# Turning a tile's rows directly behind the scatter, and projecting last, in the output stage of an expert layer

**Profiler page.** One profiled execution on the slowest core, in us unless ns is written; L12 is line 12 of the kernel. 1 busy time (PEld: TensorE's weight loads), 2 busy tenths in 40 slices (PEclk: granted clock), 3 DMA queues, 4 the chain that ended last, 5 costly groups with the idle time before them and its releaser, 6 DMA issues. The chain is left out here.

```text
span 1780.6 us, 58339 instructions
## 1 busy us (share of the span) xinstructions
PE 1570.2 (88%) x22095; PEld 1254.0 (70%) x22095; DVE 1350.0 (76%) x2826; ACT 1152.6 (65%) x2775; POOL 1232.9 (69%) x1235
## 2 busy tenths in 40 slices
PE   4899999999999999999999999689999778887883
PEld 3777777777777777777777777489999754444441
DVE  2578778877877877887887787758775449798998
ACT  3677777777777777777777776323334257777773
POOL 1576777677677677777767777567887347877665
PEclk9899999999999999999999999799999999999998
DMA  6122223222232223322232211364565245787777
GB/s 221 47 99 91 91 97 101 93 91 91 98 102 91 91 91 102 99 91 91 94 101 97 91 38 38 118 229 131 157 201 148 67 105 166 204 215 198 209 220 186
DMA packets 82020, 217.72 MB, mean 122 GB/s; under 512 B 13136, under 2 KB 14544, under 8 KB 72784
## 3 DMA queue, kind: packets, MB, share of 16 engines
q1 hardware_dynamic: 71504, 180.42, 33.3%
q0 software_dynamic: 10240, 33.56, 6.5%
HBM read 146.82 MB, written 67.11 MB: 120 GB/s over the span
## 5 line engine op out<-in xcount | busy, mean ns | idle before, releaser
L315 POOL TENSOR_TENSOR rec_hn<-rec_hn,rec_out_w 128x512 f32<-128x512 f32 x128 | 199.6, 1559 | 180.4 <-DVE rec_hn L741 180.4
L293 POOL TENSOR_TENSOR rec_hrs<-rec_harg,rec_minus_half 128x8 f32<-128x8 f32 x128 | 253.8, 1983 | 10.0
L1005 PE MATMUL exp_q_ps<-exp_wqkv,exp_rows_t 128*128 128x192 f32 x1024 | 177.6, 327 | 0.0
L707 DVE TENSOR_TENSOR rec_c<-rec_s_ps,rec_d 128x512 f32<-128x512 f32 x256 | 164.7, 685 | 16.9 <-PE rec_s_ps L423 16.6
L539 ACT ACTIVATE rec_d<-rec_l_ps 128x512 f32<-128x512 f32 x256 | 150.4, 588 | 41.5 <-PE rec_l_ps L447 41.1
L1336 POOL TENSOR_TENSOR out_x_half<-out_x_half,ln_b 128x512 f32<-128x512 f32 x104 | 132.4, 1279 | 61.3 <-DVE out_z L1512 60.7
L956 POOL DMA_INDIRECT exp_x_rows<-x_scratch,rowid x128 | 135.7, 1060 | 45.9 <-issue 25.5
L1005 PEld LDWEIGHTS exp_q_ps<-exp_wqkv,exp_rows_t 128*128 128x128 f32 x1024 | 166.0, 191 | 0.3 <-ACT exp_rows_t L1065 0.3
L761 DVE TENSOR_TENSOR rec_x_ring<-rec_x_ring,rec_hn 128x512 f32<-128x512 f32 x128 | 88.6, 693 | 100.2 <-POOL rec_hn L315 99.8
L1065 ACT ACTIVATE exp_rows_t<-exp_t_ps 128x512 f32<-128x512 f32 x128 | 69.4, 594 | 139.1 <-PE exp_t_ps L993 139.0
L467 PE MATMUL rec_o_ps<-rec_v_one,rec_c 128*64 128x65 f32 x4096 | 151.9, 226 | 7.7 <-DVE rec_c L707 7.6
(11 more groups left out here) (217 smaller groups left out, 4444.5 us busy)
## 6 DMA issues: line engine op xcount, KB each, us to landing
rec_x_ring<-in_x SPq DMA_DIRECT2D x128, 256.0 KB, 2.9
rec_ctx_ring<-in_ctx SPq DMA_DIRECT2D x128, 256.0 KB, 3.0
x_scratch<-rec_x_ring SPq DMA_DIRECT2D x128, 256.0 KB, 2.0
out_x_half<-x_scratch SPq DMA_DIRECT2D x104, 256.0 KB, 4.9
out<-out_x_half SPq DMA_DIRECT2D x104, 256.0 KB, 4.7
exp_wqkv<-in_wqkv SPq DMA_DIRECT2D x4, 1536.0 KB, 9.0
v_all<-x_scratch SPq DMA_DIRECT2D x24, 256.0 KB, 5.1
out<-v_all SPq DMA_DIRECT2D x24, 256.0 KB, 4.4
```

Of the source, the lines that this page charges most:

```text
L293: nc.gpsimd.tensor_tensor(hrs[:, G % 2], harg[:, G % 2], mhalf[:], ALU.pow).then_inc(hrs_done, 1)
L315: nc.gpsimd.tensor_tensor(h, h, w8[:], ALU.mult).then_inc(hw_done, 1)
L707: vec.tensor_tensor(cmat[e][:].rearrange("p k s -> p (k s)"), s_ps[e][:], dmat[e][:].rearrange("p k s -> p (k s)"), ALU.mult).then_inc(c_d ...
L1005: mm = nc.tensor.matmul(q_ps[m % 2][:, i * W3:(i + 1) * W3], gt[m % 2][:, i, k, :], w[:, h, k, :], start=(k == 0), stop=(k == KC - 1))
```

**Starting point.**

| what | before |
|---|---|
| median of three runs | 1779.18 us (1779.01 to 1783.75) |
| the profiled execution: time, span | 1782.55 us, 1780.6 us |
| 1630 to 1680 us, busy of 50 us: PE, DVE, ACT, POOL | 40.81, 45.84, 38.84, 35.75 us |
| same stretch: granted TensorE clock, DMA share | 1.00, 0.78 |
| ACT waits for PE's projection, 1360 us to the end | 43.8 us, 60 times |
| PE's rows wait for ACT's eviction of rows | 34.3 us, 44 times |
| DVE's add waits for PE's scatter | 32.5 us, 32 times |
| DVE's finish waits for POOL's reciprocal root | 13.1 us, 5 times |

**Computes.**

```python
x = x + xattn(layernorm(x), ctx)          # gated recurrence, 32 x 512 rows of 512
t = h = transpose(layernorm(x))           # the expert layer; 16 heads, each takes its top rows
av = einsum('hbij,hbjd->hbid', p, v)
ao = einsum('hbid,hde->hbie', av, Wo) + bo
outs = zeros_like(t).at[b_ids, tok].add(ao)
y = t + outs
yn = (y - mu) * rsqrt(var + 1e-05) * ln_g + ln_b
x = x + transpose(yn)
```

**Patch.** In PE's loop `rows(T + 2)` moves ahead of `project`, directly behind `scatter(T)`. In ACT's loop `put_projection` moves behind `put_rows(T + 2)` and `square(T - 1)`. No instruction is added or taken away, and buffers and semaphore values stay as they are.

```diff
@@ ACT's loop
         for T in range(-LEAD, TILES + 1):
-            if T % 2 == 0 and T + LEAD < 2 * PIECES and (T + LEAD >= 16 or (T + LEAD) % 4 == 0):
-                put_projection((T + LEAD) // 2)
             if 0 <= T + 2 < TILES:
                 put_rows(T + 2)
             if T > 0:
                 square(T - 1)
+            if T % 2 == 0 and T + LEAD < 2 * PIECES and (T + LEAD >= 16 or (T + LEAD) % 4 == 0):
+                put_projection((T + LEAD) // 2)
             if T >= 0 and T % 32 in (0, 4, 8, 12) and T // 32 + 1 < NC:
                 put_sums(4 * (T // 32 + 1) + T % 32 // 4)
@@ PE's loop
             if T >= 0:
                 scatter(T)
+            if 0 <= T + 2 < TILES:
+                rows(T + 2)
             if T % 2 == 0 and T + LEAD < 2 * PIECES:
                 project((T + LEAD) // 2)
-            if 0 <= T + 2 < TILES:
-                rows(T + 2)
             if T >= 0 and T % 32 in (0, 4, 8, 12) and T // 32 + 1 < NC:
                 sums_by_head(4 * (T // 32 + 1) + T % 32 // 4)
```

**Outcome.** The kernel now needs 1.1% less time.

The changed kernel takes 1758.95 us (median of four runs, 1758.59 to 1765.91), the kernel before 1780.33 us in the same comparison; the ratio that the comparison gives is 0.9886 (the two medians alone would give 0.9880), with a 95% interval from 0.9858 to 0.9915, so the gain is clear of the noise. The profiled executions have spans of 1756.9 and 1780.6 us. Of these 23.7 us, 3.8 us lie ahead of the output stage (ACT's first instruction of that stage begins at 1417.25 instead of 1421.03 us), where the change moves no instruction. The eight kernels profiled here begin that stage anywhere from 1417.25 to 1422.62 us; the three with both halves of the change are the first three (up to 1418.29 us, the others from 1420.32 us on), and whether that is chance stays open. The output stage itself went from 359.6 to 339.7 us: 19.9 us less.

The account below looks back on a forecast made before the run. A ring of PE and ACT was taken to bound the output stage, VectorE afterwards. At most 0.67 us in 27.5 groups, 18 us, less small waits, gave about 17 us: 1762 us, 8 times in 10 between 1755 and 1770.

Parts of the forecast that it names:

- a ring of PE and ACT: Output stage while projections run, 110 of 128 tiles: PE and ACT wait for each other, four tiles take 9.58 us.
- The new ring: ACT's path for two tiles after the change: 0.56, 0.84, 1.24 and 1.56 us, 4.20 us in all, 8.4 for four.
- the other two terms: In ACT's new ring: 0.56 us from eviction to square, and 1.56 us for eviction and turn of rows.
- What sets the pace after: Output stage after the change: VectorE sets the pace, at 8.91 us for four tiles as it runs without projections.
- Where the sum was too small: Output stage: gain at most ACT's 0.67 us idle for the projection in each of 27.5 groups of four, 18 us.
- a shorter stall at the attention sums: Output stage: may give back as much as small waits behind ACT's square take, one or two us.
- POOL's waits: Output stage: VectorE's waits for POOL's reciprocal root, 13.1 us, hang on POOL and stay.
- The way to the other side: On ACT the square waits for VectorE's add, delaying the projection's eviction; 55 pairs grow by 0.3 us, to 1796 us; slower: 0.03.

**Why the prediction was right.**

The prediction gave 1762 us (1755 to 1770), faster; measured were 1758.95 us, 21.4 us less than before, where 17 us less were forecast. The main cause: ACT evicted the projection ahead of rows that stood ready, and PE and ACT waited for each other; with rows and square ahead of it, ACT's wait for the projection fell from 43.8 to 7.0 us and four tiles without attention work from 9.58 to 8.90 us. In the profiled executions the output stage lost 19.9 us, 13.0 us of them by ACT's order alone.

- **What bounded the output stage before.** The prediction said: a ring of PE and ACT, not an engine that is full; ACT evicts the projection ahead of rows that PE had turned long before, and PE may turn the next rows only afterwards. This is shown: with 1.24 us of VectorE's work per four tiles left out of the kernel before, four tiles still took 9.59 us, and with only ACT's order changed they took VectorE's 8.90 us. With only PE's order changed the ring grew to 5.52 us for two tiles and the kernel to 1839.25 us.
- **The new ring.** Forecast were 4.20 us for two tiles from four durations. With VectorE relieved of its one-hot tables after the change, the ring showed at 4.19 us. That the sum came so near is in part luck: from square to the eviction of the projection it took 0.84 us, measured were 0.61; that eviction to the next it took as 1.24 us, measured were 1.39; and the other two terms, 0.56 and 1.56 us, measured 0.59 and 1.60. The path is as described, and the errors cancel.
- **What sets the pace after.** VectorE was said to, at 8.91 us for four tiles, the pace that it had before the change wherever projections had ended. Four tiles take 8.90 us, and VectorE is busy 50.00 of 50 us where it was 45.84. With its one-hot tables left out of the changed kernel, four tiles took 8.37 us until 1618 us, so it is VectorE's work that sets the 8.90 us. The Trainium skill says, in "Perfetto Trace Analysis", section Optimization Strategy, that the most contended engine can change from one part of a kernel to the next; the trace agrees, and within one stage: VectorE in groups without attention work, POOL in groups with it.
- **Where the sum was too small.** It counted 0.67 us for each of 27.5 groups of four tiles, 18 us, as if all were alike, and only guessed that a shorter stall at the attention sums may give one or two us back. In the 12 groups where PE also turns attention sums its pace had been 10.88 us, and there the sums waited 1.5 us for ACT to evict projection and rows. After the change these turns lie 10.1 us apart, and 32 tiles, half of them in groups with sums, fell from 81.8 to 74.7 us: 7.1 us, where eight times 0.67 would be 5.4. PE's half of the change does this: with ACT's order alone the turns stay 10.73 us apart and the kernel takes 1770.89 us, ratio 0.9935 instead of 0.9886. A projection between the turn of rows and the turn of sums gives ACT time to empty the single bank: PE's waits of 18.1 us in 12 turns of sums are gone after the change (7.8 us of waits for the eviction of the sums come in their place). So 18 us was not the most, as the prediction had it: from tile 12 to tile 76 the stage got 14.3 us shorter, where the sum counts 10.7 us, while its first twelve tiles gave 0.9 us, where the sum counts 2.0, and its last stretch took 1.3 us more than before.
- **POOL's waits.** The prediction kept VectorE's 13.1 us of waits for POOL's reciprocal root as a cost; 10.8 us of them are there after (9.4 and 1.4). But before the change they were no cost: with a third buffer for the sums they fell to 0.2 us and the kernel took 1782.47 us against 1782.36 us. After the change they seem to be one: POOL works there without a gap.

The timeline of POOL after the change, one group with attention work:

```profile
1529.06 1.02 POOL L1344 TENSOR_TENSOR out_rs<-out_ve,out_mhalf 128x4 f32<-128x4 f32 x1
1530.06 1.28 POOL L1336 TENSOR_TENSOR out_x_half<-out_x_half,ln_b 128x512 f32<-128x512 f32 x1
1531.29 1.51 POOL L1322 TENSOR_TENSOR out_av<-v_all,att 128x512 f32<-128x512 f32 x1
1532.76 1.06 POOL L1324 TENSOR_TENSOR out_part<-v_all,att 128x512 f32<-128x512 f32 x1
1533.96 1.27 POOL L1328 TENSOR_TENSOR out_av<-out_av,out_part 128x512 f32<-128x512 f32 x1
1535.19 1.28 POOL L1336 TENSOR_TENSOR out_x_half<-out_x_half,ln_b 128x512 f32<-128x512 f32 x1
1536.42 2.52 POOL L1336 TENSOR_TENSOR v_all<-v_all,ln_b 128x512 f32<-128x512 f32 x2
1538.88 0.22 POOL L1340 TENSOR_TENSOR out_ve<-out_variance,eps_var 128x4 f32<-128x4 f32 x1
1539.18 1.02 POOL L1344 TENSOR_TENSOR out_rs<-out_ve,out_mhalf 128x4 f32<-128x4 f32 x1
```

From one reciprocal root to the next are 10.12 us with no idle time, so by the trace POOL's own work sets these groups; no run shortened that work alone. At the first four turns of sums in the same execution (1446.68 to 1475.41 us), and in the changed kernel without VectorE's tables, these turns lie 9.5 to 9.6 us apart. So the ring of PE and ACT itself fell from 10.88 us to about 9.6 us in groups with sums, and POOL's 10.12 us hides the rest of that gain.

- **The way to the other side** (the square holds up the projection's eviction, 1796 us) did not come: ACT's squares wait 6.7 us for VectorE in the whole stage, and ACT, busy 44.30 of 50 us, has time to spare.

**What to carry to other kernels.**

Where two engines hand one small set of banks to and fro, write down the ring (each engine's order, and which bank each step waits for) and add it up; then add up the next engine's work for the same tiles, and the gain of a new order is the difference, stretch by stretch. In this kernel it paid to put first, on each engine, what the other waits for: the eviction that frees the single bank, ahead of one whose result is needed much later. A long wait on an engine that catches up afterwards is no cost; what tells is whether the pace of the engine that it depends on changes, as PE's 10.88 us here did not.

**What had not been expected.**

- **The next limit was close.** With VectorE's work per four tiles cut further by 1.24 us, the changed kernel took 1763.39 us, no less than without (ratios 0.9897 and 0.9886). Its tiles ran at 8.37 us for four until 1618 us and at 9.2 to 10.5 us afterwards, with 19.9 us of waits for x1 to arrive. In the queue a load waits behind the store that empties its buffer, about 9.3 us a round. In the changed kernel too the queue waits only 5.6 us for VectorE between 1480 and 1740 us, where it had waited 36.7 us before, and from 1605.81 to 1709.15 us its stores begin 9.4 us apart on the mean, slower than VectorE's 8.90 us; the five buffers cover the difference until VectorE waits 1.1 us near the end. By the traces this is the limit to come; no run changed the queue.
- **VectorE and POOL slow each other.** The one-hot table, which reads two tiles of SBUF, takes 0.68 us in some places of the kernel before (at 1527.97 us, where POOL stands idle) and 1.32 us in most, and POOL's first product of the attention sums takes 1.06 or 1.51 us after; without the tables that product takes 1.058 us on the mean of 11 (the first, before any tile, left out), with them 1.307 us. That VectorE slows POOL is thus shown by a run; that POOL slows VectorE is read from the timeline alone. The Trainium skill states, in "GPSIMD Engine Reference", section Specifications, that GpSimd shares its SBUF interfaces with VectorE and that VectorE's instructions with two SBUF inputs contend for them; these times agree.
- **Half of a change can be worse than nothing.** PE's order alone costs 3.25%, ACT's alone gives 0.65%, both together give 1.14%.
